# Prologue of a three-block decoder layer on eight cores: x loaded first, keys rotated in three operations, first queries taken per head from PSUM

## The chip, the cores and the metric

One Trainium2 chip runs the same program on its 8 cores. Each core has its own engines: TensorE (PE; its weight loads are listed as PEld), VectorE (DVE), ScalarE (ACT), GpSimd (POOL) and the DMA issuer SyncE (SP). The metric is the device time of the slowest core in microseconds (us). Every core takes one half (256 tokens) of one of the 4 sequences. No data passes between cores.

## The reference

`x` is 4 x 512 x 512 in float32. Three blocks follow one another, each with a residual sum and a layer norm:

```python
q = rms_norm(x @ wq_a) @ wq_b                  # 192 latent values, 16 heads of 64 plain + 64 rotated
ckv = x @ wkv_a                                # 128 latent values + 64 key values to rotate
k_nope, v = split(rms_norm(ckv[:128]) @ wkv_b) # 16 heads
q_pe, k_pe = rope(q_pe), rope(ckv[128:])       # one rotated key for all heads
x = layernorm(x + softmax([q_nope, q_pe] @ [k_nope, k_pe].T * 128 ** -0.5) @ v @ wo)
x = layernorm(x + cross_attention(x, ctx))     # 16 heads of 32, 64 context keys
x = layernorm(x + mixture(x))                  # 6 of 8 gated, 6 routed experts and 2 shared, width 256
# rope: [x1 * cos - x2 * sin, x1 * sin + x2 * cos] over the two halves of 32
```

## The kernel before

Every float32 operand of a product is split in two fp32r parts, `_hi` and `_lo`, and each product is three matmuls (hi hi, hi lo, lo hi). The high part is a ScalarE copy as a rule. The low part is a subtraction, on VectorE where the source lies in PSUM and on POOL where it is a weight. The program has three phases, one after the other: self attention (`attention_phase`, to about 160 us), cross attention and the experts. The change touches only the head of the first.

Each engine runs a queue written out by hand, in order, and semaphores join the queues. The tiles are 128 tokens: `TT` = 4 of the sequence, of which the first `QT` = 2 are the core's own; `DT` = 4 are the 128-wide slices of the 512 features. The prologue has these steps, with the engine of each:

- SP loads `wa_raw` (512 x 384, the weights of the first projection), `x_in` in two halves, the norm weights, `ktab` and `tab` (cosines and sines by token for the keys and by feature for the queries), and the weights of head pairs, `load_qk(j)` and `load_vo(j)`.
- `turn_x(t)`: TensorE transposes a tile of `x`; `keep_x` (ScalarE) and `split_x` (VectorE) make `xT_hi` and `xT_lo`. These share memory with `wvo_hi` and `wvo_lo`, which is why the trace shows them by that name, as it shows `wa_hi` as `xwq_hi` and `wa_raw` as `qc`.
- `project_x(t)`: query latents, key latents and the key values to rotate. `root_mean_squares` (ScalarE) and `scale` (VectorE) norm them. `turn_query_latents` and `turn_key_latents` transpose them.
- `turn_k` (VectorE) rotates the keys, `turn_rotated_keys` transposes them, and they are kept twice, for the two buffers of head pairs (`keep_rotated_keys` and `copy_rotated_keys`).
- `q_project(0)` makes the first pair's queries in the bank QK, `keep_q(0)` copies them out, `swap_first` makes the copy with swapped halves, and `turn_q` rotates them. For later pairs `swap(j)` on SP does the swap by DMA and POOL runs `turn_q`.
- `k_project`, `seed` (x into the output banks Y, the residual), `turn_ctx` (the context, into bank M), then `scores(0, t)`, row maximum, softmax and `normalise`.

Then come 16 periods, one for each head. In period n TensorE runs `turn(n, t)` (probabilities, transposed), `scores(n + 1, t)`, `output(n - 2)`, `values(n - 1)`, in even periods `q_project(n // 2 + 2)` or in odd ones `k_project(n // 2 + 2)`, and `weigh(n)`. So `q_project(2)`, which waits for `wqk_lo_kept` 3, stands ahead of `weigh(0)`. POOL's queue ahead of the periods holds a part of `wa_lo`, `split_qk(0)`, `c_lo`, `split_qk(1)`, `take_rest_of_q(pool, 0)`, `split_qk(2)` and `turn_q(pool, 1)`, in this order.

## Time and profile before

| | |
|---|---|
| median of 3 runs | 296.8 us (296.04 to 298.22) |
| profiled execution | 293.68 us |
| span of its slowest core, core 6 | 291.9 us (all cores 288.4 to 291.9) |
| busy of the span | PE 89%, PEld 72%, DVE 74%, ACT 54%, POOL 49% |
| instructions | 4345 |

The profile is of one execution, on the slowest core. Its span runs from the first to the last instruction, and its time has 1.8 us more around that. Busy shares are means over stages with different limits. Durations of matmuls overlap, so a series of them is better read from its first and last start.

### The profile page before, as it was taken

Reading aid. Unit: us, or ns where it says so; the run is one execution under the profiler, and the core shown is the slowest. Engines: PE = TensorE matmul, PEld = TensorE weight load, DVE = VectorE, ACT = ScalarE, POOL = GpSimd, SP = SyncE. Lnnn points to the kernel's source line nnn. Section 1 sums busy time; section 2 is a strip of 40 time slices with the busy share of each in tenths; the row PEclk is TensorE's granted clock in tenths of the full one; section 3 lists DMA queues with packets and bytes.
Section 4 is the critical chain, followed back from the end, with each engine's and each line's share of the span. In section 5 each row is a group of like instructions: output and inputs, shape, how many; then the busy total and the mean of one; then the engine's idle time right before and its main releaser. Section 6 shows DMA issues by size and latency. Waiting matters only on the chain. (4 is left out here: it accounts for less than half of the span.)

```text
span 291.9 us, 4345 instructions; the slowest of 8 cores (288.4 to 291.9 us)
## 1 busy us (share of the span) xinstructions
PE 259.2 (89%) x1477; PEld 209.4 (72%) x1477; DVE 215.5 (74%) x412; ACT 158.9 (54%) x331; POOL 142.4 (49%) x101
## 2 busy tenths in 40 slices
PE   5595878999899999999987999999889988999992
PEld 5494547677578777888776677655779787889891
DVE  0589789956587898989983542745654999999954
ACT  2268697866639595868685634324635254322132
POOL 1223348673391848674926556222232644554620
PEclk9999899999999999999998999658999999999999
DMA  4990135518035111121002145400004435634201
GB/s 104 283 316 27 40 76 149 137 30 240 29 108 190 31 80 47 64 50 58 2 1 95 51 135 152 156 0 0 2 10 163 150 128 202 207 109 145 72 0 72
DMA packets 15154, 28.55 MB, mean 98 GB/s; under 512 B 2614, under 2 KB 5366, under 8 KB 15132
## 3 DMA queue, kind: packets, MB, share of 16 engines
q1 hardware_dynamic: 15132, 28.27, 31.8%
q8 instruction: 12, 0.20, 0.3%
q14 instruction: 10, 0.08, 0.1%
HBM read 26.82 MB, written 0.52 MB: 94 GB/s over the span
## 5 line engine op out<-in xcount | busy, mean ns | idle before, releaser
L1007 POOL TENSOR_TENSOR wvo_lo<-wvo_raw,wvo_hi 128x1280 fp32r<-128x1280 f32 x8 | 23.5, 2942 | 15.4 <-ACT wvo_hi L632 15.4
L1627 PE MATMUL GU<-xT_hi,gu_hi 128*128 128x256 f32 x112 | 28.5, 287 | 2.3 <-issue 1.8
L643 ACT ACTIVATE X<-X,neg_max 128x512 f32<-128x512 f32 x32 | 21.1, 661 | 15.7 <-DVE neg_max L847 14.9
L1512 POOL TENSOR_TENSOR gu_lo<-gu_raw,gu_hi 128x1536 fp32r<-128x1536 f32 (+1 forms) x8 | 25.9, 3236 | 7.2 <-ACT gu_hi L1502 4.9
L1627 PE MATMUL GU<-xT_hi,gu_lo 128*128 128x256 f32 x112 | 28.0, 282 | 0.0
L861 DVE TENSOR_TENSOR pT_lo<-TR,pT_hi 128x512 fp32r<-128x512 f32 x32 | 21.8, 683 | 5.9 <-ACT pT_hi L650 5.8
L856 DVE TENSOR_SCALAR probs<-X,inv 128x512 f32<-128x512 f32 x32 | 24.0, 751 | 1.1
L1888 POOL TENSOR_TENSOR fh_lo<-h,fh_hi 128x256 fp32r<-128x256 f32 x12 | 9.7, 805 | 30.6 <-DVE fh_hi L1772 30.6
L1627 PEld LDWEIGHTS GU<-xT_hi,gu_hi 128*128 128x128 f32 x112 | 21.4, 191 | 4.1 <-issue 3.1
L233 POOL TENSOR_TENSOR q_lo<-q_rot,q_hi 128x512 fp32r<-128x512 f32 x8 | 10.2, 1278 | 27.6 <-ACT q_hi L614 27.6
L1721 ACT ACTIVATE silu<-GU,bias 128x256 f32<-128x256 f32 x16 | 7.5, 475 | 28.4 <-PE GU L1627 28.4
L847 DVE TENSOR_REDUCE neg_max<-X 128x1 f32<-128x512 f32 x32 | 21.8, 680 | 1.3 <-PE X L385 1.3
L399 PE MATMUL TR<-ident,probs 128*128 128x128 f32 x128 | 19.4, 274 | 3.3 <-DVE k_lo L835 1.4
L1627 PEld LDWEIGHTS GU<-xT_hi,gu_lo 128*128 128x128 f32 x112 | 21.4, 191 | 0.1
L412 PE MATMUL M<-pT_hi,c_hi 128*128 128x256 f32 x64 | 19.6, 306 | 1.6 <-DVE pT_lo L861 1.6
L399 PEld LDWEIGHTS TR<-ident,probs 128*128 128x128 f32 x128 | 15.0, 140 | 7.0 <-issue 3.9
L650 ACT ACTIVATE pT_hi<-TR 128x512 fp32r<-128x512 f32 x32 | 18.2, 594 | 3.1 <-PE TR L399 2.9
L412 PE MATMUL M<-pT_hi,c_lo 128*128 128x256 f32 x64 | 18.5, 289 | 0.0
L412 PE MATMUL M<-pT_lo,c_hi 128*128 128x256 f32 x64 | 18.4, 288 | 0.0
L1627 PE MATMUL GU<-xT_lo,gu_hi 128*128 128x256 f32 x112 | 18.0, 283 | 0.0
L1525 DVE CAST dn_hi<-dn_raw 128x1024 fp32r<-128x1024 f32 x8 | 16.4, 2045 | 0.1
L385 PE MATMUL X<-k_hi,q_hi 128*128 128x512 f32 x32 | 15.1, 473 | 0.8 <-issue 0.8
(370 smaller groups left out, 817.5 us busy)
## 6 DMA issues: line engine op xcount, KB each, us to landing
gu_raw<-in_wgu_dram SPq DMA_DIRECT2D x6, 1024.0 KB, 7.5
wvo_raw<-in_wvo_dram SPq DMA_DIRECT2D x8, 640.0 KB, 4.9
dn_raw<-in_wdn_dram SPq DMA_DIRECT2D x6, 512.0 KB, 5.2
wqk_raw<-in_wqk_dram SPq DMA_DIRECT2D x8, 320.0 KB, 7.4
stage<-in_xwkv_dram SPq DMA_DIRECT2D x2, 1024.0 KB, 7.2
stage<-in_x_dram SPq DMA_DIRECT2D x2, 512.0 KB, 9.1
stage<-in_xwq_dram SPq DMA_DIRECT2D x1, 1024.0 KB, 7.0
stage<-in_xwo_dram SPq DMA_DIRECT2D x1, 1024.0 KB, 6.4
```

The source lines that it names most:

```text
L385: mm = pe.matmul(S[t][:, :], lhsT, rhs, start=i == 0, stop=i == 2)
L399: mm = pe.transpose(TR[t][:, k * P:(k + 1) * P], probs[:, t, k * P:(k + 1) * P], ident[:, :])
L412: mm = pe.matmul(latent, lhsT, rhs, start=k == 0 and i == 0, stop=k == TT - 1 and i == 2)
L643: act.activation(S[t][:, :], S[t][:, :], ACT.Exp, bias=neg_max[:, n % 2, t:t + 1], scale=1.0, accum_out=total[:, n % 2, t:t + 1]).then_inc ...
L650: act.activation(pT_hi[:, :, t * P:(t + 1) * P], TR[t][:, :].rearrange("p (k q) -> p k q", k=TT), ACT.Copy).then_inc(s["pT_hi_kept"], 1)
L847: dve.tensor_reduce(neg_max[:, n % 2, t:t + 1], S[t][:, :], AX.X, ALU.max, negate=True)\
L856: dve.tensor_scalar(probs[:, t, :], S[t][:, :], inv[:, n % 2, t:t + 1], None, ALU.mult)\
L861: dve.tensor_tensor(pT_lo[:, :, t * P:(t + 1) * P], TR[t][:, :].rearrange("p (k q) -> p k q", k=TT), f32(pT_hi[:, :, t * P:(t + 1) * P]), ...
L1007: pool.tensor_tensor(wvo_lo[:, j % 2, :], wvo_raw[:, j % 2, :], f32(wvo_hi[:, j % 2, :]), ALU.subtract)\
L1512: pool.tensor_tensor(gu_lo[:, k % 2, 0:POOL_D, 0:width(k)], gu_raw[:, k % 2, 0:POOL_D, 0:width(k)], f32(gu_hi[:, k % 2, 0:POOL_D, 0:width( ...
L1525: dve.tensor_copy(dn_hi[:, k % 2, :, :], dn_raw[:, k % 2, :, :]).then_inc(s["dn_hi"], 1)
L1627: mm = pe.matmul(GU[k % 2 * HT + a][:, u * NQ:(u + 1) * NQ], lhsT, rhs, start=i == 0, stop=i == len(steps) - 1)
```

## The change

Loads: the first half of `x` goes ahead of `wa`, which comes in two halves with semaphores of their own, and the second half of `x` follows. `load_qk(0)` moves ahead of `ktab`, and `tab` ahead of `load_qk(1)`. Projection: `wa` is split in two steps, the high parts on ScalarE and the low ones on VectorE. Tiles 2 and 3 of `x` are turned behind `project_x(0)`. The root takes one square root for a tile. Keys: the table holds cosine and signed sine for all 64 features, and two products and one sum with a broadcast take the place of eight operations. The second buffer's rotated keys are copied by four DMAs. Queries: the first pair is projected head by head into banks of its own, and VectorE multiplies them from PSUM. Seeds: 16 fp32r matmuls from `xT_hi` and `xT_lo` with `ident_r` in place of two float32 ones from `x_in`. Several steps change their place in the queues of ScalarE, VectorE and POOL.

```diff
+            def load_x(u):
...
+            def copy_rotated_keys():
+
+                sp.wait_ge(s["abT_hi_kept"], 5)
+                sp.wait_ge(s["abT_lo_kept"], 5)
+                for part in (k_hi, k_lo):
+                    for e, r in ((0, NOPE), (1, 0)):
+                        sp.dma_start(f32(part[r:r + ROPE, 1, e, :]), f32(part[r:r + ROPE, 0, e, :])).then_inc(s["keys_copied"], 16)
+
+            wa = dram["wa"].rearrange("(k p) n -> p k n", p=P)
+            load_x(0)
+            sp.dma_start(wa_raw[:, 0:DT // 2, :], wa[:, 0:DT // 2, :]).then_inc(s["wa_loaded"], 16)
+            sp.dma_start(wa_raw[:, DT // 2:, :], wa[:, DT // 2:, :]).then_inc(s["wa_more_loaded"], 16)
+            load_x(1)
             sp.dma_start(norm_w[:, :], dram["norm_w"]).then_inc(s["small_loaded"], 16)
+            load_qk(0)
             sp.dma_start(ktab[:, :, :, :], dram["rope_tok"]).then_inc(s["small_loaded"], 16)
-            load_qk(0)
+            sp.dma_start(tab[:, :, :, :], dram["rope_T"]).then_inc(s["tab_loaded"], 16)
+            load_qk(1)
             sp.wait_ge(s["rows_set"], 1)
             sp.dma_start(rows_raw[0:BIASES, :], dram["xrows"]).then_inc(s["rows_loaded"], 16)
-            load_qk(1)
             for dst, name in ((sel_raw[:, :, :], "sel"), (masks[:, :], "xmasks"), (ctx_in[:, :], "ctx"),
                               (ln_wb[:, :, :], "xln_wb"), (head_mask[:, :, :], "head_mask"),
                               (vmask[:, :, :], "vmask")):
                 sp.dma_start(dst, dram[name]).then_inc(s["context_loaded"], 16)
-            sp.dma_start(tab[:, :, :, :], dram["rope_T"]).then_inc(s["tab_loaded"], 16)
             load_vo(0)
             load_vo(1)
             load_qk(2)
             load_qk(3)
+            wkv = dram["xwkv"].rearrange("(k p) j n -> p k j n", p=P)
+            copy_rotated_keys()
             swap(1)
-            wkv = dram["xwkv"].rearrange("(k p) j n -> p k j n", p=P)
-            sp.wait_ge(s["seeded"], 1)
+            sp.wait_ge(s["xT_done"], TT)
             sp.dma_start(xwkv, wkv[:, :, 0:2, :]).then_inc(s["stage_loaded"], 16)
...
-                pe.wait_ge(s["wa_split"], 2)
-                pe.wait_ge(s["wa_lo_first"], 1)
                 o = 0 if t < QT else QR
+                tokens = slice(t * P, (t + 1) * P)
                 for d in range(DT):
-                    for j, (lhsT, rhs) in enumerate(three(
-                            (xT_hi[:, d, t * P:(t + 1) * P], xT_lo[:, d, t * P:(t + 1) * P]),
-                            (wa_hi[:, d, o:AW], wa_lo[:, d, o:AW]))):
-                        mm = pe.matmul(QC[t][:, o:AW], lhsT, rhs, start=d == 0 and j == 0,
-                                       stop=d == DT - 1 and j == 2)
+                    if d % (DT // 2) == 0:
+                        pe.wait_ge(s["wa_hi_kept"], 1 + d // (DT // 2))
+                    for part in (xT_hi, xT_lo):
+                        pe.matmul(QC[t][:, o:AW], part[:, d, tokens], wa_hi[:, d, o:AW],
+                                  start=d == 0 and part is xT_hi, stop=False)
+                for d in range(DT):
+                    if d % (DT // 2) == 0:
+                        pe.wait_ge(s["wa_lo_kept"], 1 + d // (DT // 2))
+                    mm = pe.matmul(QC[t][:, o:AW], xT_hi[:, d, tokens], wa_lo[:, d, o:AW], start=False,
+                                   stop=d == DT - 1)
                 mm.then_inc(s["qc_done"], 1)
 
             def seed():
 
+                pe.wait_ge(s["set"], 5)
                 for u in range(QT):
-                    mm = pe.matmul(Y[u][:, :], ident[:, :], x_in[:, u, :], start=True, stop=False)
+                    for d in range(DT):
+                        for part in (xT_hi, xT_lo):
+                            mm = pe.matmul(Y[u][:, d * P:(d + 1) * P], part[:, d, u * P:(u + 1) * P], ident_r[:, :],
+                                           start=d == 0 and part is xT_hi, stop=False)
                 mm.then_inc(s["seeded"], 1)
+            def q_project_first(e):
+
+                o, r = e * DK, (2 + e) * DK
+                w_hi, w_lo = wqk_hi[:, 0, :], wqk_lo[:, 0, :]
+                steps = three((w_hi[:, o:o + DK], w_lo[:, o:o + DK]), (qaT_hi[:, 0, :], qaT_lo[:, :]))
+                steps += [(w_hi[:, r:r + DK], qaT_hi[:, 1, :]), (w_lo[0:QR2, r:r + DK], qaT_hi[0:QR2, 1, :])]
+                for i, (lhsT, rhs) in enumerate(steps):
+                    mm = pe.matmul(Q0[e], lhsT, rhs, start=i == 0, stop=i == len(steps) - 1)
+                mm.then_inc(s["q_done" if e else "first_q"], 1)
...
@@ -436,6 +475,7 @@
             def turn_ctx():
 
                 pe.wait_ge(s["context_loaded"], 96)
+                pe.wait_ge(s["q_sin_done"], 1)
...
+            project_x(0)
+            turn_x(2)
+            turn_x(3)
+            for t in range(1, TT):
                 project_x(t)
             turn_query_latents()
+            seed()
+            pe.wait_ge(s["abT_lo_kept"], 2)
+            pe.wait_ge(s["wqk_lo_kept"], 1)
+            q_project_first(0)
             turn_key_latents()
-            pe.wait_ge(s["abT_lo_kept"], 2)
-            q_project(0)
             turn_rotated_keys()
+            q_project_first(1)
             pe.wait_ge(s["abT_lo_kept"], 3)
             k_project(0)
-            seed()
             turn_ctx()
-            pe.wait_ge(s["abT_lo_kept"], 5)
             for t in range(QT):
                 scores(0, t)
...
@@ -555,12 +599,13 @@
                 act.wait_ge(s["qc_done"], t + 1)
                 parts = ((0, 0, QR), (1, QR, KVR)) if t < QT else ((1, QR, KVR),)
                 for j, o, w in parts:
-                    act.activation(sq_junk[:, o:o + w], QC[t][:, o:o + w], ACT.Square,
-                                   accum_out=ssq[:, t, j:j + 1]).then_inc(s["squared"], 1)
-                for i, (j, o, w) in enumerate(parts):
-                    act.wait_ge(s["squared"], (2 * t if t < QT else QT + t) + i + 1)
-                    act.activation(rms[:, t, j:j + 1], ssq[:, t, j:j + 1], ACT.Sqrt, bias=eps_a[:, 0:1],
-                                   scale=1.0 / w).then_inc(s["rooted"], 1)
+                    op = act.activation(sq_junk[:, o:o + w], QC[t][:, o:o + w], ACT.Square, scale=float(w) ** -0.5,
+                                        accum_out=ssq[:, t, j:j + 1])
+                op.then_inc(s["squared"], 1)
+                act.wait_ge(s["squared"], t + 1)
+                a = parts[0][0]
+                act.activation(rms[:, t, a:2], ssq[:, t, a:2], ACT.Sqrt, bias=eps_a[:, 0:1],
+                               scale=1.0).then_inc(s["rooted"], 1)
 
             def keep_query_latents():
...
+            split_wa(1)
+            act.activation(ident_r[:, :], ident[:, :], ACT.Copy).then_inc(s["set"], 1)
+            keep_x(2)
+            keep_x(3)
+            split_qk(0)
             for t in range(TT):
-                keep_x(t)
-            split_qk(0)
-            root_mean_squares(0)
-            act.wait_ge(s["centred"], 2)
-            act.activation(rows[:, :], rows_raw[:, :], ACT.Copy).then_inc(s["rows_kept"], 1)
-            for t in range(1, TT):
                 root_mean_squares(t)
...
-            act.activation(c_hi[:, :, :], qc[:, :, QR:QR + KVR], ACT.Copy).then_inc(s["c_split"], 1)
+            keep_rotated_keys()
+            split_q_first(0)
+            keep_k(0)
             split_qk(1)
-            act.activation(warm[:, 1:2], eps_a[:, 0:1], ACT.Exp)
-            keep_q(0)
-            swap_first()
-            keep_rotated_keys()
-            keep_k(0)
-            split_q(0)
+            split_q_first(1)
             act.wait_ge(s["turned_ctx"], 1)
             for c in range(2):
 
                 op = act.activation(ctxT[:, :, c * KEYS:(c + 1) * KEYS],
                                     M[:, 0:CT * KEYS].rearrange("p (k n) -> p k n", n=KEYS), ACT.Copy)
             op.then_inc(s["ctx_kept"], 1)
-            split_qk(2)
             for t in range(QT):
                 softmax(0, t)
             keep_q(1)
-            copy_rotated_keys()
+            act.wait_ge(s["scaled"], QT + TT)
+            act.activation(c_hi[:, :, :], qc[:, :, QR:QR + KVR], ACT.Copy).then_inc(s["c_split"], 1)
+            split_qk(2)
+            keep_k(1)
+            act.wait_ge(s["seeded"], 1)
             for part in range(2):
                 split_vo(0, part)
-            keep_k(1)
             split_qk(3)
+            act.wait_ge(s["centred"], 2)
+            act.activation(rows[:, :], rows_raw[:, :], ACT.Copy).then_inc(s["rows_kept"], 1)
             act.wait_ge(s["context_loaded"], 96)
             act.activation(sel[:, :, :], sel_raw[:, :, :], ACT.Copy).then_inc(s["rows_kept"], 1)
             for n in range(H):
@@ -791,7 +834,7 @@
                                   f32(xT_hi[:, :, t * P:(t + 1) * P]), ALU.subtract).then_inc(s["xT_lo_kept"], 1)
...
-                for j, (k, c) in enumerate(((k1, 0), (k2, 1), (k1, 1), (k2, 0))):
-                    dve.tensor_tensor(ktmp[:, j, :, :], k, ktab[:, :, c, :], ALU.mult).then_inc(s["k_mults"], 1)
-                dve.wait_ge(s["k_mults"], 4)
-                for c in range(2):
-                    o = c * ROPE
-                    dve.tensor_tensor(kpe[:, :, o:o + HALF], ktmp[:, 0, :, :], ktmp[:, 1, :, :], ALU.subtract)
-                    dve.tensor_tensor(kpe[:, :, o + HALF:o + ROPE], ktmp[:, 2, :, :], ktmp[:, 3, :, :], ALU.add)\
-                       .then_inc(s["k_rot"], 1)
+                k = qc[:, :, QR + KVR:AW]
+                swapped = k.rearrange("p t (a b) -> p t a b", a=2)[:, :, ::-1, :]
+                dve.tensor_tensor(ktmp[:, 0, :, :], k, ktab[:, :, 0, :], ALU.mult)
+                dve.tensor_tensor(ktmp[:, 1, :, :].rearrange("p t (a b) -> p t a b", a=2), swapped,
+                                  ktab[:, :, 1, :].rearrange("p t (a b) -> p t a b", a=2), ALU.mult)\
+                   .then_inc(s["k_mults"], 1)
+                dve.wait_ge(s["k_mults"], 1)
+                twice = [P, TT, 2, ROPE]
+                dve.tensor_tensor(kpe[:, :, :].rearrange("p t (c d) -> p t c d", c=2),
+                                  ktmp[:, 0, :, :].unsqueeze(2).to_broadcast(twice),
+                                  ktmp[:, 1, :, :].unsqueeze(2).to_broadcast(twice), ALU.add).then_inc(s["k_rot"], 1)
+
+            def turn_q_first(e):
+
+                dve.wait_ge(s["tab_loaded"], 16)
+                dve.wait_ge(s["set"], 4)
+                dve.wait_ge(s["q_done" if e else "first_q"], 1)
+                dve.tensor_tensor(q_cos[:, e, :], Q0[e], tab[:, 0, e, :], ALU.mult)\
+                   .then_inc(s["q_cos_done" if e else "first_q"], 1)
+                r = 0 if e else NOPE
+                for a, b in ((r, r + HALF), (r + HALF, r)):
+                    op = dve.tensor_tensor(q_swap[a:a + HALF, e, :], Q0[e][b:b + HALF, :], tab[a:a + HALF, 1, e, :],
+                                           ALU.mult)
+                op.then_inc(s["q_sin_done" if e else "first_q"], 1)
+                if e:
+                    dve.wait_ge(s["q_cos_done"], 1)
+                    dve.wait_ge(s["q_sin_done"], 1)
+                else:
+                    dve.wait_ge(s["first_q"], 3)
+                dve.tensor_tensor(q_rot[:, e, :], q_cos[:, e, :], q_swap[:, e, :], ALU.add)\
+                   .then_inc(s["q_turned" if e else "first_q"], 1)
+
+            def take_rest_of_first(e):
+                if e:
+                    dve.wait_ge(s["q_hi_kept"], 1)
+                    dve.wait_ge(s["q_turned"], 1)
+                else:
+                    dve.wait_ge(s["first_q"], 5)
+                dve.tensor_tensor(q_lo[:, 0, e, :], q_rot[:, e, :], f32(q_hi[:, 0, e, :]), ALU.subtract)\
+                   .then_inc(s["q_lo_kept" if e else "first_q"], 1)
+
+            def split_wa(u):
+                dve.wait_ge(s["wa_hi_kept"], u + 1)
+                part = slice(u * DT // 2, (u + 1) * DT // 2)
+                dve.tensor_tensor(wa_lo[:, part, :], wa_raw[:, part, :], f32(wa_hi[:, part, :]), ALU.subtract)\
+                   .then_inc(s["wa_lo_kept"], 1)
 
             def split_latents(js):
                 parts = ((qaT_lo[:, :], qaT_hi[:, 0, :], LB[0][:, 0:NQ], norm_q[:, 0:1]),
...
-            dve.wait_ge(s["wa_loaded"], 16)
-            dve.tensor_copy(wa_hi, wa_raw[:, :, :]).then_inc(s["wa_split"], 1)
-            dve.wait_ge(s["wa_split"], 1)
-            dve.tensor_tensor(wa_lo[:, 1:, :], wa_raw[:, 1:, :], f32(wa_hi[:, 1:, :]), ALU.subtract)\
-               .then_inc(s["wa_split"], 1)
-            for t in range(TT):
-                split_x(t)
+            split_x(0)
+            split_x(1)
+            split_wa(0)
+            split_wa(1)
+            split_x(2)
+            split_x(3)
             dve.wait_ge(s["small_loaded"], 32)
             for j in range(2):
 
                 dve.tensor_scalar(norm_q[:, j:j + 1], norm_w[:, j:j + 1], A_SCALE, None, ALU.mult)\
                    .then_inc(s["small_made"], 1)
 
-            dve.wait_ge(s["rows_loaded"], 16)
-            less_means(heads_of(rows_raw[0:1, :]), mean[0:1, 0:XH], s["centred"], 0)
-            dve.wait_ge(s["wa_lo_first"], 1)
+            dve.wait_ge(s["wa_lo_kept"], 2)
             for t in range(TT):
                 scale(t)
             dve.wait_ge(s["small_made"], 2)
             split_latents((0, 1))
             turn_k()
             split_latents((2,))
-            turn_q(dve, 0)
+            turn_q_first(0)
             split_rotated_keys()
+            take_rest_of_first(0)
             split_k(0)
+            turn_q_first(1)
+            take_rest_of_first(1)
             row_max(0, 0)
             row_max(0, 1)
             normalise(0, 0)
             normalise(0, 1)
+            dve.wait_ge(s["rows_loaded"], 16)
+            less_means(heads_of(rows_raw[0:1, :]), mean[0:1, 0:XH], s["centred"], 0)
+            split_k(1)
 
             dve.wait_ge(s["rows_kept"], 1)
             dve.tensor_tensor(rows[LOW:LOW + BIASES, :], rows_raw[0:BIASES, :], f32(rows[0:BIASES, :]), ALU.subtract)\
                .then_inc(s["small_made"], 1)
-            copy_rotated_keys()
-            split_k(1)
 
             dve.wait_ge(s["context_loaded"], 96)
             dve.tensor_scalar(mask_b[:, :, :], head_mask[:, :, :], ln_wb[:, 1, 0:1], None, ALU.mult)\
@@ -1008,18 +1083,13 @@
                     .then_inc(s["wvo_lo_kept"], 1)
 
             pool.memset(rows_raw[:, :], 0.0).then_inc(s["rows_set"], 1)
-            pool.wait_ge(s["rows_set"], 1)
-            pool.wait_ge(s["wa_split"], 1)
-            pool.tensor_tensor(wa_lo[:, 0:1, :], wa_raw[:, 0:1, :], f32(wa_hi[:, 0:1, :]),
-                               ALU.subtract).then_inc(s["wa_lo_first"], 1)
             split_qk(0)
+            split_qk(1)
             pool.wait_ge(s["c_split"], 1)
             pool.tensor_tensor(c_lo[:, :, :], qc[:, :, QR:QR + KVR], f32(c_hi[:, :, :]), ALU.subtract)\
                 .then_inc(s["c_split"], 1)
-            split_qk(1)
-            take_rest_of_q(pool, 0)
+            turn_q(pool, 1)
             split_qk(2)
-            turn_q(pool, 1)
             for n in range(H):
                 j = n // 2
                 if n % 2 == 0 and j + 1 < PAIRS:
```

## Rows read from the trace of the kernel before

**Rows 1.** The page, busy tenths of TensorE in 40 equal slices of the span.
```profile
PE   5595878999899999999987999999889988999992
```

**Rows 2.** Timeline, 0 to 22 us: start, duration, engine, line, operation, idle before.
```profile
9.55 0.96 DVE L927 CAST xwq_hi<-qc 128x1536 fp32r<-128x1536 f32 x1 [6.84 <-DMA qc<-in_wa_dram]
...
10.89 1.97 PE L305 MATMUL Y<-ident,stage 128*128 128x128 f32 x8 [4.71 <-DMA stage<-in_x_dram]
...
14.44 0.42 PE L318 MATMUL X<-xwq_hi,wvo_hi 128*128 128x384 f32 x1
...
15.57 0.74 ACT L639 ACTIVATE wqk_hi<-wqk_raw 128x640 fp32r<-128x640 f32 x1 [0.25 <-DMA wqk_raw<-in_wqk_dram]
...
21.24 0.27 PE L318 MATMUL TR<-xwq_hi,wvo_lo 128*128 128x192 f32 x1
...
21.95 0.29 ACT L562 ACTIVATE rms<-ssq,eps_a 128x1 f32<-128x1 f32 x1
```

**Rows 3.** Timeline, 22 to 34 us, same columns.
```profile
23.76 0.90 DVE L808 TENSOR_TENSOR ktmp<-qc,ktab 128x128 f32<-128x128 f32 x4
...
23.78 0.39 PE L361 MATMUL QK<-qaT_hi,wqk_hi 128*128 128x256 f32 x1 [0.24 <-DVE qaT_hi L823]
...
24.86 1.28 POOL L1017 TENSOR_TENSOR c_lo<-qc,c_hi 128x512 fp32r<-128x512 f32 x1 [6.89 <-ACT c_hi L744]
...
24.90 1.39 DVE L813 TENSOR_TENSOR kpe<-ktmp 128x128 f32<-128x128 f32 x1
...
25.43 1.28 ACT L746 ACT_TABLE_LOAD   x1
26.10 1.57 POOL L1002 TENSOR_TENSOR wqk_lo<-wqk_raw,wqk_hi 128x640 fp32r<-128x640 f32 x1
26.21 1.61 DVE L812 TENSOR_TENSOR kpe<-ktmp 128x128 f32<-128x128 f32 x1
...
27.74 0.28 DVE L813 TENSOR_TENSOR kpe<-ktmp 128x128 f32<-128x128 f32 x1
27.95 0.74 DVE L823 SCALAR_TENSOR_TENSOR cT_lo<-M,norm_w,cT_hi 128x512 fp32r<-128x512 f32 x1
...
33.81 0.47 PE L385 MATMUL X<-k_hi,q_hi 128*128 128x512 f32 x1 [0.81 <-issue]
```

**Rows 4.** Windows, TensorE alone: duration, busy us (instructions), granted clock, DMA share, GB/s.
```profile
26.00:28.00 2.00, 0.00 (x0) 1.00 0.00 0
28.00:32.00 4.00, 3.92 (x10) 0.57 0.26 84
```

**Rows 5.** Timeline, 34 to 48 us, columns as in rows 2.
```profile
37.22 0.60 ACT L597 ACTIVATE q_raw<-QK 128x512 f32<-128x512 f32 x1 [0.25 <-PE QK L361]
...
37.84 2.48 SPq L257 DMA_DIRECT2D q_swap<-q_raw  x4
37.84 1.21 ACT L588 ACTIVATE k_hi<-TR 64x512 fp32r<-64x512 f32 x2
...
38.15 1.57 DVE L957 TENSOR_TENSOR rows<-rows_raw,rows 6x512 fp32r<-6x512 f32 x1
...
39.75 1.41 DVE L835 TENSOR_TENSOR k_lo<-TR,k_hi 64x512 fp32r<-64x512 f32 x2
...
41.64 1.29 POOL L222 TENSOR_TENSOR q_swap<-q_swap,tab 128x512 f32<-128x512 f32 x1 [2.46 <-DMA q_swap<-q_raw]
...
42.52 0.46 DVE L963 TENSOR_SCALAR xmask_b<-head_mask,xln_wb 128x64 f32<-128x64 f32 x1
...
43.03 1.09 ACT L650 ACTIVATE pT_hi<-TR 128x512 fp32r<-128x512 f32 x2
...
45.60 0.38 PE L412 MATMUL M<-pT_hi,c_hi 128*128 128x256 f32 x1 [0.97 <-DVE pT_lo L861]
...
47.13 0.60 PE L399 MATMUL TR<-ident,probs 128*128 128x128 f32 x4
```

**Rows 6.** Windows: duration, busy us (instructions) of PE, PEld, DVE, ACT, POOL, granted clock, DMA.
```profile
50.00:60.00 10.00, 9.84 (x52) 7.20 (x50) 8.36 (x17) 8.42 (x19) 5.94 (x6) 1.00 0.39 105
```

89 lines of the change are left out of this document (43 added, 46 removed).

## The prediction, made before the changed kernel was run

> **What bounds the kernel now.** I read the slices first [rows 1]. TensorE is nearly always busy from the sixth slice on and only half busy ahead of it; TensorE's first digits are 5 5 9 5 8, and the change touches just this stretch. So the question is when the 16 attention periods start, and whether they then keep their pace. In the stretch after the start TensorE is busy for 9.84 of 10.00 us [rows 6], and each period needs the scores, the transposes and the weighted sum of the one before it. I take a shift at the first turn of period 1 (`turn(1, 0)`, 47.13 us [rows 5]) as a shift of the end, one for one.
>
> In the prologue the timeline shows three legs. Leg 1, loads and projection: `x` lands and TensorE turns it from 10.89, the projection runs from 14.44 to 21.5, and the last root ends at 22.24 [rows 2]. Leg 2, from latents to scores: VectorE turns the keys from 23.76 to 28.02, and the first scores start at 33.81 [rows 3]. Leg 3, from scores to steady state: the second pair's queries are kept at 37.82 (I call this moment K), ScalarE copies the first transposed probabilities from 43.03, the weighted sum starts at 45.60, and `turn(1, 0)` follows at 47.13 [rows 5].
>
> **Leg 1.** Before, 768 KB of `wa` had landed at 9.55 and 512 KB of `x` more at 10.89 [rows 2]. With `x` first, its 512 KB land, by the same slope of 1.34 us for 512 KB, at about 8.9, and all 1,280 KB still at 10.9. The turns take 2.0 us as before (1.97), end 10.9, and ScalarE keeps and VectorE splits both tiles until 12.2 where it was later before. The split of `wa` now stands behind that: two ScalarE copies of 128x768 and two VectorE subtractions, about 0.9 us each (ScalarE's 640 columns took 0.74 [rows 2]; by VectorE's cast of 1,536 columns in 0.96 it would be 0.5, by POOL's 640 in 1.57 [rows 3] 1.9, and these are the bounds). The first high part is ready near 12.0, the last low part near 14.0, so tile 0 is projected by 14.9 instead of 16.5. Then TensorE must still turn tiles 2 and 3 (1 to 2 us, they were ahead of the projection) and project tiles 1 to 3. From 14.44 to 21.5 there are 24 matmuls of 384 columns and 24 of 192; by columns tiles 1 to 3 are two thirds of it, 4.7 us. That is 14.9 + 1.0 + 4.7 = 20.6 against 21.5. In ScalarE's queue `split_qk(0)` (0.74) still precedes the roots, `rows` has left, and one square root a tile goes. The last root moves by −0.85 us. Bounds: −2.0 if the first transposes run at TensorE's upper level, +0.6 if the stop-and-go projection of tile 0 stays at the lower one.
>
> **Leg 2.** The key rotation falls from 8 operations to 3. Before they ran from 23.76 to 28.02, four products in 0.90 and then sums and differences of 1.39, 1.61 and 0.28 among them [rows 3]: one 128x128 shape costs 0.28 or five times that. The two long ones began inside POOL's `c_lo` (24.86 to 26.14) and `wqk_lo` (26.10 to 27.67) and ended 0.15 us behind each; both now come later on POOL, so that stall goes. The new three hold 256, 256 and 512 columns, by 0.28 for 128 about 0.35 + 0.35 + 0.65 = 1.35 instead of 4.26: −2.9.
> What is late next is ScalarE: its Exp table load (1.28 [rows 3]) now stands between the query latents and the key latents. Query latents are kept by about 22.0, table and warm-up end near 23.5, the latents' low part (0.74) ends at 25.75 instead of 28.69, −2.9 with leg 1's part in it. ScalarE loses `keep_q(0)` and the four swap copies, some 2.3 us that stood beside VectorE's stall and gave the path nothing back. The seeds are 16 matmuls of 128 columns ahead of the first queries, in idle time of TensorE between 21.5 and 23.78; at 0.11 us each (a lower bound of 0.06, an upper of 0.13 from the twelve in 1.53 [rows 5]) 1.8 us, hidden but for 0.4, which does not reach `cT_lo`. The Trainium skill, "TensorE: Matmul & The Clock Gate", section "Back-to-back issue gap", has about 81 ns for such a pair of weight load and matmul at 128 columns; by it, an estimate, the seeds take 1.3 us and are hidden wholly, and the sum is the same.
>
> Then VectorE's queue is longer than before. Ahead of the first scores stand: first head 4 operations of 256 columns or fewer, 1.55; low rotated keys 1.35; low first query 0.4; low keys 1.35; of the second head cosine and sine products 1.2, because `turn_ctx` on TensorE waits for them (they read the bank M that it writes) and the scores stand behind it. All by 0.7 us for 64x512, as `k_lo` from TR has it [rows 5], half for 256 columns, less the overlap of neighbours: 5.9 us from `cT_lo` to the scores' release; before, 28.69 to 33.81 was 5.1 with TensorE's start in it. So a wait is added on TensorE, and everything in its queue waits with it. First scores: 25.75 + 5.9 + 0.5 = 32.15 against 33.81, −1.65.
> But TensorE then idles from the end of `k_project(0)`, near 26.6, to 31.7. The trace has one idle stretch of this kind: 25.8 to 28.07, and behind it the mean granted clock of 28 to 32 was 0.57, where in 26 to 28 it was 1.00: 3.4 of the 4 us at the lower of its two levels, 1.2 and 2.4 GHz [rows 4]. So the scores and `q_project(1)` probably run partly at 1.2 GHz. At the upper level K moves by −1.9 (the scores are a little ahead of VectorE's row maximum); with both wholly at the lower level their extra 1.4 + 1.2 us bring K to about 0. I take the middle, **K −0.9**; bounds −3.0 and +1.4, with leg 1's.
>
> **Leg 3.** Gone: the copies of the rotated keys, 1.21 on ScalarE and 1.41 on VectorE [rows 5], now four DMAs of 128 KB. SP issues them behind `load_qk(3)` and ahead of `swap(1)`; by the row of 2.48 us for four issues they are out long before K, and are wanted only by period 1's scores. `tab` and the larger `ktab` also move ahead in SP's queue, and `load_qk(0)` ahead of `ktab`; VectorE asks for it only behind `split_x(3)` near 16.5, and the first 1.8 MB are in by 13, so nothing waits. If the key copies were late, `swap(1)` would start late by up to 2.5. Added between K and period 0 on ScalarE: `c_hi` 0.6, `split_qk(2)` 0.7, `rows` 0.6, less 1.2: +0.5 after overlaps. On VectorE: the mean of the bias row, and the low part of the rows now last but two, behind a wait for ScalarE. That and the mask product are the kind that waited for POOL (1.57 for 6x512; 0.46 for 128x64, which ended 0.05 behind POOL's 1.29 of 41.64 [rows 5]): 0 to 1.8 more.
> The larger item is POOL's queue. `c_lo` and `split_qk(2)` were done by K; now they stand behind it, and `split_qk(2)` behind `turn_q(1)`. From K: `c_hi` 0.6, `c_lo` 1.28, cosine 1.3; the swap lands at K + 3.8 as before (41.64 − 37.82), two operations 1.3 each, and `wqk_lo` 1.57: K + 8.0. `q_project(2)`, ahead of `weigh(0)` on TensorE, waits for it; before, the weighted sum had already started at K + 7.8. Now ten matmuls (1.3) and then twelve (1.5) give `turn(1, 0)` at K + 10.8 instead of K + 9.3: +1.5. TensorE is out of work from about K + 4.3 to K + 8.0, longer than the gap that halved the clock. The lower level lasted 3.4 us there [rows 4]; as long a one over the restart would cost half of 3.4 us, 1.7. With half of that, **+2.3**; bounds +0.5 (ScalarE alone) and +4.3 (all 22 matmuls at the lower level).
>
> **Sum.** −0.9 + 2.3 = +1.4 us. The profiled execution took 293.68 (span 291.9, 1.8 around it), the median of the runs shown is 296.8; the shift goes onto the median: 298.2 us, +0.5%. A measurement of this kernel can tell about 1% from no change.
>
> **Rivals.** *The prologue pays* (0.27): TensorE stays at 2.4 GHz in both gaps, leg 1 comes in at its better bound, and `wqk_lo` of pair 2 is there in time: K −3.0 and +0.5 behind it, −2.5, 294.3. For it: the 2.9 us of leg 2 are sure, by two stalled rows. Against: the four waits in series from K on.
> *Two cold restarts* (0.20), the slower side: the lower level covers both the scores and `q_project(2)`: K 0, and 1.5 + 1.7 behind it, +3.2, 300.0. It decides from the point where TensorE sits idle longer than the 2.3 us of 25.8 to 28.07 [rows 4]; both gaps are. The Trainium skill, "TensorE: Matmul & The Clock Gate", section "HAM oscillation — how this bites in real kernels", describes such bursts between waits restarting at the lower level; the trace agrees at 28 us.
> *The change doesn't do what it says* (0.10): `x` lands no sooner, the first DMAs sharing the engines; leg 1 is 0 and the sum +2.2, 299.0.
> Forecast 0.43. A fifth of all this lies below 293.6 (the far side of the first rival) or above 301.0 (the second with a poor leg 1); between them is the range. Faster by over 1% (below 293.8) is the better half of the first rival and a tail, 0.18; slower (above 299.8) is most of the second, and tails of the others, 0.24; between, 0.58.
>
> **What would show it.** Right: the first transposes near 9 us; key rotation in 1.4 us; first scores near 32; `wqk_lo` of pair 2 as the last releaser of `q_project(2)`; a TensorE gap of over 3 us ahead of it; a granted clock near 0.5 behind it. Wrong: no such gap, or periods that catch up with the loss.

## The result and the profile after

| | before | after |
|---|---|---|
| median of 5 runs | 296.3 us (295.04 to 298.22) | 303.26 us (300.69 to 304.2) |
| profiled execution | 293.68 us | 303.59 us |
| spans of the cores, median | 290.1 us | 296.75 us |

The ratio is 1.02, 95% interval 1.0147 to 1.0254. In some executions a part of the chip runs at a lower granted clock, as cores 0 and 1 do in the last 55 us of the profiled one (0.81, spans some 5 us longer), so the ratios and all times below the table leave out the executions that are slower by it, and rows are compared as medians over the eight cores. By these the time goes from 296.3 to 302.1 us: the changed kernel is slower by 6 us, where +1.4 was forecast, and it lies above the range, whose end was 301.0. Rows of core 1 are taken only ahead of 60 us.

The page of the changed kernel (core 1), tenths of TensorE's busy time and of its granted clock in 40 slices, the lines that answer to [rows 1]:

```profile
PE   5697566999799999999996999999889798999992
...
PEclk9689596999999999999999999659999998888887
```

The first busy digits were 5 5 9 5 8 and are 5 6 9 7 5 6 6. The 5 of the clock line (fifth slice, from 30 us on) and the 6 two slices on are the two places that the rest of this text is about. The 6 and the 8 of the second and third slices lie in leg 1. In 8 to 16 us the mean granted clock is 0.57 to 0.79 on every core here, and it was so on six of the eight before the change.

The timeline of the changed kernel, core 1, legs 1 and 2 (start, duration, engine, line, operation, idle before); it answers to [rows 2, 3]:

```profile
7.81 1.09 PE L320 MATMUL Y<-ident,stage 128*128 128x128 f32 x8 [1.63 <-DMA stage<-in_x_dram]
...
22.27 0.29 ACT L607 ACTIVATE rms<-ssq,eps_a 128x1 f32<-128x1 f32 x1
...
23.40 0.28 PE L347 MATMUL Y<-ident_r,wvo_hi 128*128 128x128 f32 x1
23.51 0.27 PE L347 MATMUL Y<-ident_r,wvo_lo 128*128 128x128 f32 x1
...
24.08 0.43 DVE L851 TENSOR_TENSOR ktmp<-qc,ktab 128x256 f32<-128x256 f32 x1
...
24.43 0.42 DVE L852 TENSOR_TENSOR ktmp<-qc,ktab 128x256 f32<-128x256 f32 x1
...
24.88 0.69 DVE L857 TENSOR_TENSOR kpe<-ktmp 128x512 f32<-128x512 f32 x1
...
26.50 0.75 DVE L903 SCALAR_TENSOR_TENSOR cT_lo<-TR,norm_w,cT_hi 128x512 fp32r<-128x512 f32 x1 [0.93 <-ACT cT_hi L620]
...
33.52 0.45 PE L480 MATMUL M<-ident,ctx_in 64*128 64x64 f32 x2 [5.25 <-DVE q_swap L870]
...
33.89 0.79 PE L424 MATMUL X<-k_hi,q_hi 128*128 128x512 f32 x1
```

`x` is turned from 7.81 and the last root ends at 22.56; in the medians below leg 1 gains 0.9 us, as worked out in the sum. The rotation takes 1.5 us where it took 4.26. Then TensorE waits 5.25 us for the products of the second head, with the scores behind `turn_ctx` in its queue.

Leg 3 of the same core, same columns; it answers to [rows 5]:

```profile
38.83 0.60 ACT L635 ACTIVATE q_raw<-QK 128x512 f32<-128x512 f32 x1 [0.47 <-PE QK L394]
39.33 0.62 ACT L801 ACTIVATE c_hi<-qc 128x512 fp32r<-128x512 f32 x1
...
40.03 1.74 POOL L1089 TENSOR_TENSOR c_lo<-qc,c_hi 128x512 fp32r<-128x512 f32 x1 [7.16 <-ACT c_hi L801]
...
43.23 1.29 POOL L225 TENSOR_TENSOR q_swap<-q_swap,tab 128x512 f32<-128x512 f32 x1 [0.20 <-DMA q_swap<-q_raw]
...
44.59 1.59 POOL L230 TENSOR_TENSOR q_rot<-q_cos,q_swap 128x512 f32<-128x512 f32 x1
45.09 1.15 DVE L1038 TENSOR_SCALAR xmask_b<-head_mask,xln_wb 128x64 f32<-128x64 f32 x1
45.09 1.08 ACT L690 ACTIVATE pT_hi<-TR 128x512 fp32r<-128x512 f32 x2
46.14 1.54 POOL L1077 TENSOR_TENSOR wqk_lo<-wqk_raw,wqk_hi 128x640 fp32r<-128x640 f32 x1
...
47.73 0.58 PE L394 MATMUL QK<-qaT_hi,wqk_hi 128*128 128x256 f32 x1 [3.42 <-POOL wqk_lo L1077]
...
51.06 0.58 PE L451 MATMUL M<-pT_hi,c_hi 128*128 128x256 f32 x1
...
53.78 0.82 PE L438 MATMUL TR<-ident,probs 128*128 128x128 f32 x4
```

The chain K, `c_hi`, `c_lo`, cosine, swap, sum, `wqk_lo(2)` is there step by step and ends at K + 8.25 (K = 39.43). Behind it TensorE needs 3.33 us for the ten matmuls of `q_project(2)` and 2.72 for the twelve of `weigh(0)`.

Windows of that core (start and end, width, busy time and count of each engine, granted clock, DMA share, GB/s), and under them one of core 4, where the same wait of TensorE stands further left; they answer to [rows 4, 6]:

```profile
29.00:36.00 7.00, 2.48 (x7) 2.01 (x8) 5.51 (x11) 3.06 (x7) 1.54 (x1) 0.60 0.26 74
...
48.00:54.00 6.00, 6.00 (x24) 5.10 (x25) 2.56 (x6) 1.83 (x5) 6.00 (x4) 0.50 0.23 66
...
29.00:36.00 7.00, 3.65 (x11) 2.99 (x12) 4.95 (x11) 2.69 (x7) 1.53 (x1) 0.52 0.39 118
```

0.50 means that TensorE had its lower level, 1.2 GHz, for the whole of 48 to 54. It is busy 6.00 of 6.00 us there and needs 6.05 us for its 22 matmuls, where e2 below has 3.39. That is what to see in this window: a full busy digit beside a clock of 0.5 is a loss which no list of waits names.

All kernels side by side. Every time is the median over the eight cores of one profiled execution, in us, read from their timelines. K is the end of `keep_q(1)`, w(n) the start of `weigh(n)`.

| kernel | last root | `cT_lo` | scores | K | w(0) | `turn(1, 0)` | w(0) to w(1) | w(1) to w(2) | w(3) to w(4) | w(5) | span |
|---|---|---|---|---|---|---|---|---|---|---|---|
| before | 22.6 | 29.0 | 34.0 | 38.0 | 45.8 | 47.3 | 4.9 | 10.0 | 10.1 | 88.2 | 290.1 |
| after | 21.6 | 26.3 | 33.0 | 38.5 | 50.2 | 52.9 | 6.3 | 10.0 | 11.0 | 94.5 | 296.8 |
| e1_weights_early | 21.3 | 26.0 | 32.6 | 38.1 | 47.0 | 49.7 | 7.6 | 9.9 | 10.3 | 92.3 | 294.9 |
| e2_gap_filled | 20.7 | 25.4 | 32.0 | 38.3 | 49.4 | 50.9 | 4.9 | 10.0 | 10.0 | 91.1 | 294.0 |
| e3_before_late | 23.4 | 28.7 | 34.2 | 38.6 | 49.7 | 52.4 | 6.5 | 10.0 | 10.4 | 95.0 | 296.6 |
| e4_keys_alone | 22.8 | 26.4 | 34.2 | 39.2 | 47.0 | 49.0 | 4.9 | 10.0 | 9.7 | 90.0 | 292.4 |
| e5_ctx_filled | 20.7 | 25.4 | 31.9 | 36.0 | 47.5 | 50.2 | 6.7 | 9.9 | 10.7 | 91.6 | 293.3 |
| e6_scores_first | 20.7 | 25.3 | 29.5 | 35.9 | 45.1 | 47.8 | 6.4 | 10.0 | 10.1 | 88.9 | 291.3 |
| e7_books_later | 21.1 | 25.8 | 32.4 | 38.0 | 44.9 | 46.8 | 6.9 | 11.5 | 10.5 | 91.4 | 293.4 |
| e8_all | 21.7 | 26.4 | 30.6 | 36.0 | 43.2 | 45.4 | 6.9 | 11.5 | 10.2 | 89.3 | 291.7 |
| e9_books_in_waits | 21.4 | 26.1 | 30.3 | 35.7 | 43.3 | 46.2 | 6.4 | 10.0 | 10.6 | 87.1 | 291.4 |
| e10_kv_load_early | 21.2 | 25.9 | 30.0 | 35.5 | 43.2 | 46.1 | 6.4 | 10.0 | 10.8 | 87.2 | 289.6 |
| e11_all_moved | 21.5 | 26.2 | 30.4 | 35.8 | 43.4 | 46.4 | 6.4 | 10.0 | 9.6 | 86.6 | 288.8 |
| e12_after_quarters | 21.6 | 26.3 | 33.0 | 39.0 | 50.8 | 53.6 | 6.7 | 10.0 | 9.6 | 93.9 | 296.7 |

From w(5) to w(15) every kernel takes 68.9 us, so what the edits do is done ahead of w(5). The stretch behind w(15), which no edit touches, takes 132.9 to 134.6 us in the median, so spans differ by up to 1.7 us for reasons outside the prologue, and w(5) is the better measure. Leg 1 differs by 1 us from execution to execution of kernels that have it in common (20.7 to 21.7), so differences of a column behind it are best taken from the column before.

### The profile page after: what moved, and what is told of

Its sections match the earlier page's. It is cut to its first block and busy times, and to the rows that moved or that the text cites. A ratio compares the mean times of both kernels' runs of the same rounds, so it can differ in the third digit from the quotient of the medians.

```text
span 301.8 us, 4368 instructions; the slowest of 8 cores (295.8 to 301.8 us)
## 1 busy us (share of the span) xinstructions
PE 266.8 (88%) x1489; PEld 218.1 (72%) x1489; DVE 211.1 (70%) x412; ACT 157.5 (52%) x326; POOL 139.5 (46%) x99
## 5 line engine op out<-in xcount | busy, mean ns | idle before, releaser
L1697 PE MATMUL GU<-xT_hi,gu_hi 128*128 128x256 f32 x112 | 30.1, 298 | 1.2 <-issue 0.8
L683 ACT ACTIVATE X<-X,neg_max 128x512 f32<-128x512 f32 x32 | 21.1, 661 | 17.0 <-DVE neg_max L921 16.3
L1697 PE MATMUL GU<-xT_hi,gu_lo 128*128 128x256 f32 x112 | 29.8, 296 | 0.0
L1582 POOL TENSOR_TENSOR gu_lo<-gu_raw,gu_hi 128x1536 fp32r<-128x1536 f32 (+1 forms) x8 | 25.8, 3221 | 7.2 <-ACT gu_hi L1572 4.8
L1077 POOL TENSOR_TENSOR wqk_lo<-wqk_raw,wqk_hi 128x640 fp32r<-128x640 f32 x8 | 12.5, 1558 | 27.3 <-ACT wqk_hi L679 27.3
L1697 PEld LDWEIGHTS GU<-xT_hi,gu_hi 128*128 128x128 f32 x112 | 23.3, 208 | 2.3 <-issue 1.2
L1697 PEld LDWEIGHTS GU<-xT_hi,gu_lo 128*128 128x128 f32 x112 | 23.4, 209 | 0.2
L235 POOL TENSOR_TENSOR q_lo<-q_rot,q_hi 128x512 fp32r<-128x512 f32 x7 | 9.0, 1280 | 25.4 <-ACT q_hi L654 25.4
L1697 PE MATMUL GU<-xT_lo,gu_hi 128*128 128x256 f32 x112 | 19.0, 296 | 0.0
L1697 PEld LDWEIGHTS GU<-xT_lo,gu_hi 128*128 128x128 f32 x112 | 16.6, 209 | 0.0
```

The lines of the kernel that those rows point to most:

```text
L683: act.activation(S[t][:, :], S[t][:, :], ACT.Exp, bias=neg_max[:, n % 2, t:t + 1], scale=1.0, accum_out=total[:, n % 2, t:t + 1]).then_inc ...
L1077: pool.tensor_tensor(wqk_lo[:, j % 2, :], wqk_raw[:, j % 2, :], f32(wqk_hi[:, j % 2, :]), ALU.subtract)\
L1582: pool.tensor_tensor(gu_lo[:, k % 2, 0:POOL_D, 0:width(k)], gu_raw[:, k % 2, 0:POOL_D, 0:width(k)], f32(gu_hi[:, k % 2, 0:POOL_D, 0:width( ...
L1697: mm = pe.matmul(GU[k % 2 * HT + a][:, u * NQ:(u + 1) * NQ], lhsT, rhs, start=i == 0, stop=i == len(steps) - 1)
```

## The experiments

My theory after the result: the loss is leg 3, by the late `c_hi` and `split_qk(2)`, and by the lower clock level behind the two gaps of TensorE. Rivals: the loss lies in other parts of the new prologue, or in side work of ScalarE and VectorE between K and the first period. Each time below stands against that of the kernel before, executed alongside.

**e1_weights_early.**
```diff
@@ scalar: c_hi and split_qk(2) ahead of softmax(0, t), as before the change
+            act.activation(c_hi[:, :, :], qc[:, :, QR:QR + KVR], ACT.Copy).then_inc(s["c_split"], 1)
+            split_qk(2)
             for t in range(QT):
                 softmax(0, t)
             keep_q(1)
@@ gpsimd
-            turn_q(pool, 1)
             split_qk(2)
+            turn_q(pool, 1)
```


> The changed kernel, with c_hi and split_qk(2) back ahead of the first softmax on ScalarE, and c_lo and split_qk(2) ahead of turn_q(1) on POOL. Theory A (POOL's order keeps q_project(2) waiting, and the idle stretch halves the clock): from K to turn(1, 0) 14.35 us falls to about 9.5, the 3.4 us wait for wqk_lo goes, no lower clock near 47 us, and the time falls by 5 to 6 us to about the kernel before, 296 to 298. Rival B (the loss sits elsewhere, a slower pair of cores in the experts or later phases): the stretch shortens but the time stays within 2 us of 303.

Measured: 299.37 us against 295.93, ratio 1.0103 (0.9998 to 1.0208). K to `turn(1, 0)` falls from 14.35 to 11.63, where 9.5 was expected, and the time stays above the 296 to 298 expected. TensorE is not kept busy by it, though: on core 4 a wait of the same length now stands ahead of `weigh(0)`.

```profile
46.48 0.58 PE L451 MATMUL M<-pT_hi,c_hi 128*128 128x256 f32 x1 [3.54 <-DVE pT_lo L935]
```

The next releaser is `pT_lo`, which follows `pT_hi`, which stands on ScalarE behind two halves of `wvo_hi`, `wqk_hi(3)`, `rows` and `sel`. So POOL's queue is about 2.7 of the 5 us of leg 3, and the side work of ScalarE and VectorE was just behind it.

**e2_gap_filled.**
```diff
                 if n == 0:
+                    pe.wait_ge(s["k_lo_kept"], 4)
+                    for _ in range(14):
+                        pe.matmul(QK[:, :], qaT_hi[:, 0, 0:P], cT_hi[:, :], start=True, stop=True)
                 if n % 2 == 0 and n // 2 + 2 < PAIRS:
                     q_project(n // 2 + 2)
```


> The changed kernel with 14 matmuls of 512 columns, whose result is overwritten, ahead of q_project(2). They fill the wait and leave it in place. Theory A1 (of the 5 us, 1.5 are the wait and 3.5 the lower clock behind it): K to turn(1, 0) falls from 14.35 to about 11, the granted clock near 47 us stays 1.00, the time falls by 3 to 3.5 us. Rival A2 (the wait alone makes the loss): no gain, or up to 1 us worse by the fill.

Measured: 298.94 us against 295.93, ratio 1.014 (0.9989 to 1.0291). TensorE of core 4 and its window 46 to 54:

```profile
44.12 3.42 PE L540 MATMUL QK<-cT_hi,qaT_hi 128*128 128x512 f32 x14
...
47.38 0.28 PE L394 MATMUL QK<-qaT_hi,wqk_hi 128*128 128x256 f32 x1
...
49.23 0.38 PE L451 MATMUL M<-pT_hi,c_hi 128*128 128x256 f32 x1
...
50.77 0.60 PE L438 MATMUL TR<-ident,probs 128*128 128x128 f32 x4
...
46.00:54.00 8.00, 8.00 (x49) 6.71 (x48) 6.04 (x13) 4.43 (x10) 7.91 (x6) 1.00 0.24 63
```

With nothing changed but idle time filled, the ten matmuls take 1.85 us and the twelve 1.54, against 3.33 and 2.72. So the lower level costs 2.7 us in leg 3. K to `turn(1, 0)` falls to 12.7 only, where 11 was expected, because `q_project(2)` starts at K + 9.3 in the median, 1.0 us later than in the changed kernel: the filling ends late, and on the five cores with the lower level all the way to K `wqk_lo(2)` is late itself (K + 8.9 on core 4). w(5) is 3.4 earlier, but 1.0 of that is leg 1 and 1.0 the shorter w(3) to w(4), which the edit does not touch, and against it scores to K took 6.6 for 5.6. In the time alone the gain is not certain (the interval holds 1.02); in the rows it is. The Trainium skill, "TensorE: Matmul & The Clock Gate", section "HAM oscillation — how this bites in real kernels", prices such a penalty as the time spent at the lower level times (1 − 1.2/2.4); for the 6.05 us here that gives, an estimate, 3.0 us; the two traces have 2.7 between them.

**e3_before_late.** The kernel before, with nothing but the order of the changed one for `c_hi` and pair 2.
```diff
@@ scalar
-            act.activation(c_hi[:, :, :], qc[:, :, QR:QR + KVR], ACT.Copy).then_inc(s["c_split"], 1)
...
-            split_qk(2)
             for t in range(QT):
                 softmax(0, t)
             keep_q(1)
+            act.activation(c_hi[:, :, :], qc[:, :, QR:QR + KVR], ACT.Copy).then_inc(s["c_split"], 1)
+            split_qk(2)
@@ gpsimd: c_lo behind split_qk(1) and take_rest_of_q(pool, 0)
-            split_qk(2)
             turn_q(pool, 1)
+            split_qk(2)
```


> The kernel before, with only the late order: c_hi and split_qk(2) behind keep_q(1) on ScalarE, c_lo, then turn_q(1), then split_qk(2) on POOL. Theory A: K to turn(1, 0) goes from 9.33 to 13 or more and the kernel becomes 3.5 to 6 us slower, the whole loss of the change. Against it, c_lo also leaves the key rotation's side, which gives up to 1.3 us back in leg 2. Rival B: less than 2 us slower.

Measured: 301.2 us against 295.93, ratio 1.018 (1.0039 to 1.032), by two executions only; K to `turn(1, 0)` 13.99 against 9.33, w(5) +6.8, of which 0.8 lies in leg 1. TensorE of core 4 and its window:

```profile
47.60 0.58 PE L361 MATMUL QK<-qaT_hi,wqk_hi 128*128 128x256 f32 x1 [3.33 <-POOL wqk_lo L1002]
...
46.00:54.00 8.00, 6.40 (x24) 5.51 (x25) 4.39 (x10) 3.82 (x9) 7.92 (x6) 0.59 0.37 121
```

This order alone, in the old prologue, gives the whole loss, 6.0 us behind the last root: the same wait, the same clock behind it. With e2, which takes the clock away and leaves the wait, it shows the cause. e1 shows that undoing the order in the changed kernel is not enough, as other work waits just behind it.

**e4_keys_alone.** The kernel before, with `turn_k` in three operations and nothing else.
```diff
-        ktab = m.sb("ktab", [P, TT, 2, HALF])
+        ktab = m.sb("ktab", [P, TT, 2, ROPE])
...
-                for j, (k, c) in enumerate(((k1, 0), (k2, 1), (k1, 1), (k2, 0))):
-                    dve.tensor_tensor(ktmp[:, j, :, :], k, ktab[:, :, c, :], ALU.mult).then_inc(s["k_mults"], 1)
...
+                dve.tensor_tensor(ktmp[:, 0, :, :], k, ktab[:, :, 0, :], ALU.mult)
...
```

> The kernel before with the key rotation in 3 operations and nothing else. Theory C (the number of operations costs little, POOL's two operations beside them cost the time): the second product or the sum still ends behind c_lo (26.1) or wqk_lo (27.7), so the rotation ends near 26.5 to 28.0 in place of 28.02 and the time falls by 0 to 1.5 us. Rival D (the operations themselves): it takes 1.5 us as in the changed kernel, the end is at 25.4 and the time falls by 2.6.

Measured: 296.47 us against 295.93, ratio 1.0027 (0.9973 to 1.0081). Core 4:

```profile
24.07 0.69 DVE L814 TENSOR_TENSOR kpe<-ktmp 128x512 f32<-128x512 f32 x1
...
27.00 1.73 ACT L606 ACTIVATE q_swap<-q_raw 32x256 f32<-32x256 f32 x4
...
33.16 0.47 PE L385 MATMUL X<-k_hi,q_hi 128*128 128x512 f32 x1 [1.52 <-POOL q_lo L233]
```

The rotation takes 1.5 us and `cT_lo` is 2.6 us earlier, as rival D has it. Theory C falls: the three operations do not meet POOL's at all but for 0.4 us at their end, and there it is POOL's `c_lo`, begun at 24.37, that takes 1.52 us instead of 1.28. The time does not fall, against both: the scores start at 34.2 as before (34.0), because `keep_q(0)`, the four copies of `swap_first` and `q_lo` on POOL then set them, and K comes 1.2 us later, from scores to K 5.4 us for 4.0. I had written that ScalarE's copies "stood beside VectorE's stall and gave the path nothing back". Only while the stall is there; the first queries from PSUM are the part of the change that turns the shorter rotation into earlier scores.

**e5_ctx_filled.**
```diff
             k_project(0)
+            for _ in range(18):
+                pe.matmul(S[0][:, :], qaT_hi[:, 0, 0:P], cT_hi[:, :], start=True, stop=True)
             turn_ctx()
```


> The changed kernel with 18 matmuls of 512 columns, overwritten later, between k_project(0) and turn_ctx, where TensorE sits idle for 5.2 us. The waits stay. Theory A (half of leg 2's missing gain is the lower clock on the first scores and q_project(1)): granted clock 1.00 at the scores, from the first scores to K 4.2 us where the changed kernel has 5.6, K earlier by 1.4; leg 3 stays at about 14. Rival: K is set by VectorE's queue and does not move.

Measured: 299.06 us against 295.31, ratio 1.0127 (1.0059 to 1.0195). Core 4, TensorE and its window:

```profile
26.37 4.25 PE L564 MATMUL X<-cT_hi,qaT_hi 128*128 128x512 f32 x18
...
32.01 0.50 PE L424 MATMUL X<-k_hi,q_hi 128*128 128x512 f32 x1
...
29.00:36.00 7.00, 5.27 (x26) 3.76 (x24) 6.08 (x13) 3.39 (x10) 1.55 (x1) 1.00 0.45 120
```

From scores to K it is 4.05 us where the changed kernel has 5.56 and the one before 4.02: the first gap costs 1.5 us by the clock. Leg 3 keeps its 14.3.

**e6_scores_first.** e1 and the two waits between the first scores and the second head undone, on three engines:
```diff
@@ tensor
-            turn_ctx()
             for t in range(QT):
                 scores(0, t)
             q_project(1)
+            turn_ctx()
@@ scalar
+            for t in range(QT):
+                softmax(0, t)
             split_q_first(1)
+            keep_q(1)
             act.wait_ge(s["turned_ctx"], 1)
...
-            for t in range(QT):
-                softmax(0, t)
-            keep_q(1)
@@ vector
             split_k(0)
-            turn_q_first(1)
-            take_rest_of_first(1)
             row_max(0, 0)
             row_max(0, 1)
+            turn_q_first(1)
             normalise(0, 0)
             normalise(0, 1)
+            take_rest_of_first(1)
```


> e1 (weights early) with turn_ctx behind q_project(1), so that the first scores no longer wait for the second head's products, and with the row maxima ahead of these on VectorE. Theory (the added wait costs leg 2): first scores earlier by 2.5 us than in e1, K earlier by 1.5 to 2.5, time 1.5 to 2.5 us below e1. Rival: the lower clock and VectorE's own queue take it back, K moves by less than 0.7.

Measured: 295.08 us against 295.31, ratio 1.0005 (0.9971 to 1.0039). The scores start 3.1 us earlier than in e1, K is 2.1 earlier, w(5) 3.4. On core 4 the wait is shorter and has another releaser:

```profile
29.57 0.47 PE L424 MATMUL X<-k_hi,q_hi 128*128 128x512 f32 x1 [3.15 <-DVE k_lo L916]
```

So the wait that I had priced at 1.2 us of VectorE's queue was worth about twice that, 2.5 (0.6 of the 3.1 is leg 1). On core 4 the scores of e1 stood behind the second half of `k_lo` (0.7), the products of the second head (1.3) and `turn_ctx` (0.4), and need none of them. K gains only 1.5 of the 2.5, because from scores to K it is 6.4 us here for 5.6: the gap of 3.15 us still has the lower level behind it.

**e7_books_later.** e1, and the side work for bias rows and masks moved into the periods:
```diff
@@ scalar, end of period(n)
+                if n == 1:
+                    act.activation(rows[:, :], rows_raw[:, :], ACT.Copy).then_inc(s["rows_kept"], 1)
+                    act.activation(sel[:, :, :], sel_raw[:, :, :], ACT.Copy).then_inc(s["rows_kept"], 1)
@@ vector, end of period(n)
+                if n == 0:
+                    less_means(heads_of(rows_raw[0:1, :]), mean[0:1, 0:XH], s["centred"], 0)
+                if n == 1:
+                    dve.tensor_tensor(rows[LOW:LOW + BIASES, :], ...
+                if n == 3:
+                    dve.tensor_scalar(mask_b[:, :, :], ...
```

> e1 with the row bookkeeping (mean of the bias row, the split of rows, sel, the head mask) taken from between K and period 0 to the ends of periods 0, 1 and 3. Theory (what is left of leg 3 in e1, 11.6 against 9.3, is VectorE's wait for this and the lower clock behind TensorE's idle 3.5 us): the first copy of transposed probabilities K + 4.2 in place of K + 5.7, from K to turn(1, 0) 8 to 9 us, time 2.5 to 3.5 below e1. Rival: the work comes back in the periods, nothing gained.

Measured: 297.84 us against 295.31, ratio 1.0097 (1.0057 to 1.0137). K to `turn(1, 0)` is 8.87, less than before the change, and still w(5) is only 0.8 earlier than in e1: w(1) to w(2) has grown from 9.9 to 11.5. The rival holds: most of the work came back in the periods.

**e8_all.** e6 and e7 together, and
```diff
             k_project(0)
+            for _ in range(13):
+                pe.matmul(S[0][:, :], qaT_hi[:, 0, 0:P], cT_hi[:, :], start=True, stop=True)
             for t in range(QT):
                 scores(0, t)
```

> All together: weights early, first scores ahead of turn_ctx, bookkeeping later, and 13 filling matmuls ahead of the first scores. If the parts add up: first scores near 30.5, K near 34.5 to 35.5, turn(1, 0) near 43.5 against 47.3 in the kernel before, and 3 to 4 us faster than the kernel before, ratio 0.987 to 0.990. If the lost time comes back later in the periods, within 1% of the kernel before.

Measured: 295.05 us against 295.31, ratio 1.0003 (0.9961 to 1.0044). The scores come at 30.6 as expected, K at 36.0 and `turn(1, 0)` at 45.4, where 43.5 was expected, and the time is that of the kernel before. `turn(1, 0)` is 1.9 us earlier than in the kernel before and w(5) 1.15 later. TensorE and VectorE of core 4 show where the 3 us went:

```profile
49.34 0.36 PE L462 MATMUL TR<-ol_hi,wvo_hi 128*128 128x256 f32 x1 [1.35 <-DVE pT_lo L938]
...
56.10 0.47 PE L496 MATMUL QK<-rows,sel 64*128 64x512 f32 x1 [1.33 <-ACT sel L741]
...
47.30 1.29 DVE L1012 SCALAR_TENSOR_TENSOR rows_raw<-mean,rows_raw 1x512 f32<-1x512 f32 x1
```

The bias row's mean now delays `pT_lo` of the period, and `sel` comes after the matmul that wants it. Moving side work off one path had put it onto the next.

**e9_books_in_waits.** e8 with the same work in waits of its trace:
```diff
@@ scalar, period(0)
                 keep_turned(n, 1)
+                if n == 0:
+                    act.activation(rows[:, :], rows_raw[:, :], ACT.Copy).then_inc(s["rows_kept"], 1)
+                    act.activation(sel[:, :, :], sel_raw[:, :, :], ACT.Copy).then_inc(s["rows_kept"], 1)
@@ vector
             split_k(1)
+            less_means(heads_of(rows_raw[0:1, :]), mean[0:1, 0:XH], s["centred"], 0)
@@ vector, period(0), behind row_max(1, 1)
+                    dve.tensor_tensor(rows[LOW:LOW + BIASES, :], ...
```


> As e8_all, with the bias and selection work put into waits that its trace shows: less_means of the bias row behind split_k(1) on VectorE (1.85 us idle there, the work is 1.9), the copies of rows and sel on ScalarE ahead of split_q(1) in period 0 (1.68 us idle), rows_lo ahead of normalise(1, 0) (0.98 us idle). Theory (in the first periods each piece of side work costs what it holds up, and nothing in a wait): in e8_all TensorE waits 1.35 us for pT_lo (less_means ahead of it) and 1.33 us for sel; both go, the period gaps from weigh(0) to weigh(2), 7.5 and 11.4 us, become about 6.3 and 10.0, and the time is 2.0 to 2.7 us under e8_all, 293 us, ratio about 0.99. Rival (the periods up to the fifth have slack of their own in other waits, so that gains there are eaten): 295 to 296, no difference from e8_all.

Measured: 293.19 us against 295.5, ratio 0.994 (0.9898 to 0.9981). The gaps are 6.4 and 10.0 as worked out, w(5) is 2.2 us earlier than in e8. The theory of this run holds in the rows, and its rival falls there. The time is faster than the kernel before, clear of noise; against e8 the intervals of the ratio overlap, and the median span does not show the gain (291.4 for 291.7), as the stretch behind w(15) took 134.6 us in this execution and 133.1 in that of e8.

**e10_kv_load_early.**
```diff
             load_qk(2)
+            sp.wait_ge(s["xT_done"], TT)
+            sp.dma_start(xwkv, wkv[:, :, 0:2, :]).then_inc(s["stage_loaded"], 16)
             load_qk(3)
             copy_rotated_keys()
             swap(1)
-            sp.wait_ge(s["xT_done"], TT)
-            sp.dma_start(xwkv, wkv[:, :, 0:2, :]).then_inc(s["stage_loaded"], 16)
```


> As e9_books_in_waits, with the load of the first half of the context weights (1 MB) ahead of load_qk(3), so that it no longer stands in front of the weights that follow swap(1). No wait for the first half is seen in e8_all, so theory: within 0.3 us of e9. Rival (the transfers of the first microseconds are what the queue is short of): the copies of rotated keys or swap(1) land earlier or later by over 1 us and the time moves with them.

Measured: 294.69 us against 295.5, ratio 0.9965 (0.9927 to 1.0003). No column of the table up to w(5) moves by over 0.3 us against e9, and the intervals of the two overlap. The time itself is 1.5 us above e9, not within 0.3, and no row shows why. No wait for the first half of these weights stands in either trace.

**e11_all_moved.** e10, and the second half of the context weights loaded in two:
```diff
                 if j + 2 < PAIRS:
                     load_qk(j + 2)
+                if j == 3:
+                    sp.wait_ge(s["kv_done"], 1)
+                    sp.dma_start(xwkv[:, :, 0, :], wkv[:, :, 2, :]).then_inc(s["quarter_loaded"], 16)
                 swap(j)
                 load_vo(j)
                 if j == 3:
                     sp.wait_ge(s["kv_done"], 2)
-                    sp.dma_start(xwkv, wkv[:, :, 2:4, :]).then_inc(s["stage_loaded"], 16)
+                    sp.dma_start(xwkv[:, :, 1, :], wkv[:, :, 3, :]).then_inc(s["stage_loaded"], 16)
```


> As e10_kv_load_early, with the second half of the context weights loaded in two: the third quarter as soon as the first is used (a period earlier), the fourth as before. Theory (the gap from weigh(3) to weigh(4) holds a wait for this transfer, 0 to 1.7 us by core): the gap goes from about 10.0 to at most 8.9, the time 0.8 to 1.2 us under e10. Rival (that wait only stands in front of another one in the same period): within 0.3 us of e10.

Measured: 293.69 us against 295.5, ratio 0.9933 (0.989 to 0.9977), the fastest of all with e9. w(3) to w(4) is 9.6 on each of the eight cores; in e10 it was 9.6 to 13.8. w(5) is 0.6 earlier than in e10 and the time 1.0, with intervals that overlap; the bound of 8.9 for the gap was too low.

**e12_after_quarters.** The changed kernel with that edit alone:
```diff
+                    sp.dma_start(xwkv[:, :, 0, :], wkv[:, :, 2, :]).then_inc(s["quarter_loaded"], 16)
...
-                    sp.dma_start(xwkv, wkv[:, :, 2:4, :]).then_inc(s["stage_loaded"], 16)
+                    sp.dma_start(xwkv[:, :, 1, :], wkv[:, :, 3, :]).then_inc(s["stage_loaded"], 16)
```

> The changed kernel with nothing but the second half of the context weights loaded in two, the third quarter a period earlier. It tells where the loss of the changed kernel between the first periods and the fifth arises: the trace of core 4 has the gap from weigh(3) to weigh(4) at 11.4 us against 9.6 before, with TensorE waiting 1.68 us for this transfer. Theory (the transfer takes longer there, 7.7 us against 6.6, and TensorE waits for it): the gap falls to 9.0 to 9.7 and the time by 1.0 to 1.7 us, ratio about 1.010 to 1.015 where the changed kernel has 1.02. Rival (the longer gap comes from something else in the period): gap and time stay.

Measured: 299.82 us against 295.5, ratio 1.0157 (1.0094 to 1.022). Core 4 of the changed kernel, then of e12, with the loads on SP's queue:

```profile
80.37 0.50 PE L496 MATMUL QK<-rows,sel 64*128 64x512 f32 x1 [1.68 <-DMA stage<-in_xwkv_dram]
...
72.60 0.39 SPq L307 DMA_DIRECT2D stage<-in_xwkv_dram  x1
```

```profile
80.34 0.49 PE L499 MATMUL QK<-rows,sel 64*128 64x512 f32 x1
...
64.59 0.38 SPq L305 DMA_DIRECT2D stage<-in_xwkv_dram  x1
...
74.32 0.39 SPq L310 DMA_DIRECT2D stage<-in_xwkv_dram  x1
```

The third quarter is asked for 15.7 us ahead of its use, where it was asked for 6 us ahead of the point from which TensorE waits; the wait is gone, and the gap is 9.6 on all cores where it was 9.7 to 11.5. w(5) gains only 0.6, because w(0) came 0.7 later in this execution. The ratio is just above what was expected (1.010 to 1.015), and its interval holds the changed kernel's 1.02, so the time alone tells nothing; the gap does, and the rival falls.

## Why the prediction was wrong

**Leg 1: right in the sum, by luck.** −0.85 worked out, −0.9 measured, but two steps cancel, and they are the two bounds that the prediction named. The first transposes ran at the upper level, 1.09 us for 1.97, and began earlier than worked out, at 6.4 for 8.9 in the median. The projection of tile 0 stayed at the lower level for most of its length, on core 4 a product every 0.32 us where it is 0.17 behind it. So all that the early `x` gained was spent in TensorE by the end of tile 3, at 20.9 for 20.6.

**Leg 2 to the scores: nearly right.** `cT_lo` −2.9 worked out, −2.7 measured; scores −1.65 and −1.0. The rotation took 1.5 for the 1.35 worked out, the seeds 0.11 us each as taken. From `cT_lo` to the scores it is 6.6 us for the 6.4 worked out, and 5.0 before for 5.1; e6 shows what stands in it. The stall of the rotation did go, but by e4 because the shorter rotation ends before POOL's operations matter, not only because these come later.

**K: mis-sized, +0.5 for −0.9.** The step was "I take the middle", between both levels of TensorE's clock from scores to K. The scores, 5.25 us after the last matmul, ran at the lower level wholly and `q_project(1)` in part: from scores to K +1.5 where +0.75 was taken. e5 takes just this 1.5 away. In e2, which is the same kernel up to K, it was +2.6 on five of the eight cores, the prediction's own price for both wholly at the lower level.

**Leg 3: the step that failed, +5.0 for +2.3.** Its waits were right: `wqk_lo(2)` at K + 8.25 for K + 8.0, TensorE idle 3.42 us ahead of it. What failed is the term for the clock: "as long a one over the restart would cost half of 3.4 us, 1.7", taken by half. All 22 matmuls ran at the lower level, 6.05 us of them against 3.39 in e2; that is 2.7 us where 0.85 was put in, 1.8 of the 2.7 us by which leg 3 was short. The rest is 0.55 for the ten matmuls of `q_project(2)`, priced at 1.3 us at the upper level where they take 1.85, and 0.3 for their later start, K + 8.3. By these two even the outer bound, +4.3, was short. I had one row of a restart, after a wait of 2.3 us, and gave a restart after a longer one the same duration and half the weight. The rival *Two cold restarts*, at 0.20, is what happened: it had the mechanism in both places and the same short price (300.0).

**One for one: not quite.** `turn(1, 0)` moved by +5.6, w(5) by +6.3. The rest is the wait for the context weights between w(3) and w(4), +0.9 in the median, which e12 and e11 remove. In the other direction it fails more: e7 has `turn(1, 0)` 0.5 us earlier than before the change and e8 1.9, yet w(5) is 3.3 and 1.15 later. Periods 0 to 4 carry side work and a transfer of their own; from period 5 on the shift is kept exactly.

**The sum.** K +0.5, K to `turn(1, 0)` +5.0, periods +0.9, together 6.4 for the +6.3 at w(5) and the +6.65 of the spans. e3 shows that the late `c_hi` and `split_qk(2)` alone are worth this (6.0 behind the last root, 0.3 of it in w(3) to w(4)); what legs 1 and 2 gained was given back by the first gap.

**Rivals.** *The prologue pays* falls: both gaps ran at the lower level and `wqk_lo(2)` was late. Its condition is not met by e1 or e6 either, which have `wqk_lo(2)` in time and still the lower level behind a gap. e9 comes nearest, with the first gap filled, the side work in waits and `weigh(0)` at the upper level, and there the kernel is faster (0.994, where this rival forecast 294.3 for 296.8, 0.992). *The change doesn't do what it says* falls: `x` is turned 4 us earlier on the median of the cores, 6.4 for 10.6.

## What to carry to other kernels

When work is moved out of a prologue, follow each operation to the one that waits for it in the steady state, in every queue that it shares: here two copies of 0.6 and 0.7 us, put 14 and 5 us later on ScalarE in the median, held TensorE for 3.4 us and cost 6 with what followed. Price a gap of TensorE twice, as the wait and as all the matmuls behind it at the lower level, until a row shows otherwise. And judge a start of the loop by a milestone behind the last period that has work of its own (here w(5)), not by the first period's start.

## What the runs showed of the hardware

**A restart after a longer wait.** Before the change the stretch at the lower level had been 3.4 us [rows 4]. After the waits of 5.25 and 3.42 us TensorE was busy without a break from 47.73 on and still had 0.50 in all of 48 to 54, longer than that one row had made me think. Nor is the length fixed for one and the same wait. In e2 the wait of 5.2 us is followed on core 1 by a mean granted clock of 0.79 over 29 to 44, and on core 4 by 0.50 over all of it, though TensorE was busy there for 12.18 of the 15 us. Core 1 first:

```profile
29.00:44.00 15.00, 10.59 (x45) 8.16 (x46) 11.68 (x20) 9.89 (x20) 7.02 (x5) 0.79 0.40 114
...
29.00:44.00 15.00, 12.18 (x35) 9.14 (x36) 8.91 (x17) 8.50 (x17) 5.46 (x5) 0.50 0.35 105
```

Four more cores have 0.50 to 0.55 there. What decides between the two is not shown.

**VectorE and POOL can hold each other up, whichever is second.** The low part of `rows`, 6x512 with both inputs in SBUF, in e9 and in e11, each with the POOL operation beside it on core 4:

```profile
43.83 1.39 DVE L959 TENSOR_TENSOR rows<-rows_raw,rows 6x512 fp32r<-6x512 f32 x1
...
43.39 1.29 POOL L235 TENSOR_TENSOR q_lo<-q_rot,q_hi 128x512 fp32r<-128x512 f32 x1 [0.96 <-ACT q_hi L656]
```

```profile
42.31 0.68 DVE L962 TENSOR_TENSOR rows<-rows_raw,rows 6x512 fp32r<-6x512 f32 x1
...
42.60 1.53 POOL L235 TENSOR_TENSOR q_lo<-q_rot,q_hi 128x512 fp32r<-128x512 f32 x1 [0.74 <-ACT q_hi L659]
```

Where POOL had begun (43.39), VectorE's operation ends 0.54 behind POOL's end and takes 1.39 instead of 0.68. Where VectorE had begun, it is POOL's that takes 1.53 instead of 1.29. In the changed kernel `xmask_b`, 128x64, took 1.15 (0.46 in [rows 5]) and ended at 46.24, just behind POOL's `q_rot` at 46.18. The Trainium skill, "SBUF — State Buffer", section "SBUF: two separate sides", says that the pair of ports which the two share is an exclusive lock for the whole instruction, where VectorE has two inputs in SBUF and GpSimd reads SBUF; by that rule, the trace agrees in both directions. An operation with one input in PSUM was not held up: in e1 `pT_lo` took 0.68 us (from 45.75, core 4) in the middle of POOL's `q_lo` (45.12 to 46.38).
